# V windows of a local attention built through DRAM in place of transfers within SBUF

### What is the reference?

```python
def local_attention(q, k, v):
    b, h, n, d = q.shape
    w = WINDOW                      # 32
    nw = n // w
    bq = q.reshape(b, h, nw, w, d)
    ...
    def look(t):
        p = jnp.pad(t, ((0, 0), (0, 0), (1, 0), (0, 0), (0, 0)))
        return jnp.concatenate([p[:, :, :nw], p[:, :, 1:]], axis=3)
    bk2, bv2 = (look(bk), look(bv))
    ...
    sim = jnp.einsum('bhwie,bhwje->bhwij', bq, bk2) * QK_SCALE
    sim = jnp.where(mask, -jnp.finfo(sim.dtype).max, sim)
    attn = jax.nn.softmax(sim, -1)
    out = jnp.einsum('bhwij,bhwje->bhwie', attn, bv2)
    return out.reshape(b, h, n, d)
```

### Which lines change?

Each chunk's `Vs` (now laid out chunk by chunk, both head halves together) is written to a DRAM tensor `vspill` in two transfers, one for each 128 tokens. Two transfers, one for each head half, read it back into V2 as windows of 64 rows that overlap by 32; the first chunk of a layer needs four, since it has no window before. The halo copies are gone, the windows stand in V2 in another order, and the waits follow suit.

```diff
--- before.py
+++ after.py
@@ -131,6 +131,17 @@
     }
 
 
+def window_reads(m):
+    return 16 * (2 * (m + 1) + 2 * (m // G + 1))
+
+
+def key_windows(spilled, t0, r):
+
+    src = spilled[t0:t0 + KEYS, r, :]
+    rows, cols = src.ap
+    return bass.AP(src.tensor, src.offset, [rows, [rows[0] * W, C * NW], cols])
+
+
 def program(nc, a):
 
     with ExitStack() as ctx:
@@ -170,7 +181,7 @@
         xl = sb("xl", [P, 2, T], F32R)
         raw = sb("raw", [P, 3 * INNER])
         w1raw = sb("w1raw", [P, 2 * F])
-        Vs = sb("Vs", [P, 2, C, 512])
+        Vs = sb("Vs", [P, C, 2, 512])
         V2 = sb("V2", [P, 2, 4 * C, 512])
         E = sb("E", [P, C, HP, 2, KEYS])
         PT = sb("PT", [P, HP, P])
@@ -235,7 +246,7 @@
             bn_done mv_done rs1_done xn_done xT_done qkv1_done u1_done qk1_done v1_done kv_done kvs_done
             qT_done xsum_done wc_done dn_done nm_done cp_done gt_done dv_done rd_done t1_done t2_done o1_done y1_done x1_done memset_done pool_set sel_done
             tab_in w_in w1_in veca_in wo_in w2_in vecc_in whv_done whk_done whq_done wlv_done wlk_done wlq_done w1h_done w1l_done xa_done xs_done xh_done xl_done
-            vproj_done vs_done v2_in v2_halo k_in qe_in qo_in proj_done sq_done mul_done rot_done norm_done rc_done ln_done r_done
+            vproj_done vs_done v_out v2_in k_in qe_in qo_in proj_done sq_done mul_done rot_done norm_done rc_done ln_done r_done
             rh_done rhl_done rkb_done khat_done k_halo rqt_done rq_done s_done e_done m_done sub_done p_done rs_done
             ri_done pt_done pts_done pn_done o_done ots_done wo_done xb_done cb_done z_act mu_done
             zsq_done var_done zln_done rstd_done zn_done zb_done zh_done zl_done h_done gelu_done hm_done w2_done
@@ -291,30 +302,30 @@
                     e.wait_ge(s["mul_done"], (m - 1) * 16)
                 e.dma_start(rope[:, m % 2, :, :], a["c_rope"][m % G]).then_inc(s["tab_in"], 16)
 
+            def spill(m):
+
+                if m >= G:
+                    e.wait_ge(s["v2_in"], window_reads(m - G + 1))
+                for c in range(C):
+                    e.wait_ge(s["vs_done"], m * 4 + 2 * c + 2)
+                    t0 = m % G * T + c * P
+                    e.dma_start(a["vspill"][t0:t0 + P], Vs[:, c, :, :]).then_inc(s["v_out"], 16)
+
             def windows(m):
 
-                e.wait_ge(s["vs_done"], m * 4 + 4)
-                if m:
-                    e.wait_ge(s["v2_halo"], m * 32)
+                e.wait_ge(s["v_out"], (m + 1) * C * 16)
                 if m >= 2:
                     e.wait_ge(s["o_done"], (m - 1) * C)
+                t0, slot, wins = m % G * T, m % 2, C * NW
+                spilled = a["vspill"].rearrange("(w k) r n -> k w r n", k=W)
                 for r in range(2):
-                    for w in range(NW):
-                        e.dma_start(V2[r * DH + W:(r + 1) * DH, m % 2, C * w:C * w + C, :],
-                                    Vs[w * W:(w + 1) * W, r, :, :]).then_inc(s["v2_in"], 16)
-                    for w in range(NW - 1):
-                        e.dma_start(V2[r * DH:r * DH + W, m % 2, C * w + C:C * w + 2 * C, :],
-                                    Vs[w * W:(w + 1) * W, r, :, :]).then_inc(s["v2_in"], 16)
-                    e.dma_start(V2[r * DH:r * DH + W, m % 2, 1, :], Vs[P - W:P, r, 0, :]).then_inc(s["v2_in"], 16)
-
-            def halo(m):
-
-                e.wait_ge(s["v2_in"], (m + 1) * 256)
-                if m:
-                    e.wait_ge(s["o_done"], (m - 1) * C + 1)
-                for r in range(2):
-                    e.dma_start(V2[r * DH:r * DH + W, 1 - m % 2, 0, :],
-                                V2[r * DH + W:(r + 1) * DH, m % 2, 4 * C - 1, :]).then_inc(s["v2_halo"], 16)
+                    p0, w0 = r * DH, t0 // W
+                    if w0:
+                        both = key_windows(a["vspill"], t0 - W, r)
+                        e.dma_start(V2[p0:p0 + KEYS, slot, :, :], both).then_inc(s["v2_in"], 16)
+                    else:
+                        e.dma_start(V2[p0 + W:p0 + KEYS, slot, :, :], spilled[:, 0:wins, r, :]).then_inc(s["v2_in"], 16)
+                        e.dma_start(V2[p0:p0 + W, slot, 1:wins, :], spilled[:, 0:wins - 1, r, :]).then_inc(s["v2_in"], 16)
 
             def keys(m):
 
@@ -345,6 +356,7 @@
             weights_d(0)
             tables(0)
             tables(1)
+            spill(0)
             windows(0)
             keys(0)
             e.wait_ge(s["x1_done"], G1)
@@ -360,10 +372,10 @@
                 if m == 1:
                     e.wait_ge(s["scratch_out"], 16)
                 if m:
+                    spill(m)
                     windows(m)
                     keys(m)
                 queries(m)
-                halo(m)
                 if g == 0 and l + 1 < DEPTH:
                     weights_a(l + 1)
                 if g == 2 and l + 1 < DEPTH:
@@ -551,7 +563,7 @@
                     if i == 0 and h == 1:
                         e.wait_ge(s["e_done"], n * C + C)
                     if i == 1 and h == HQ - 1:
-                        e.wait_ge(s["v2_in"], n * 256 + 256)
+                        e.wait_ge(s["v2_in"], window_reads(n))
                     if i == 2 and h == 1:
                         e.wait_ge(s["ots_done"], n * 4 + 2)
                     ins = e.transpose(ps[:, (PTB, WO)[i % 2], h * P:(h + 1) * P], E[:, c, i % 2 * HQ + h, :, :], ident[:, :])
@@ -566,7 +578,7 @@
                         for r, h in ((0, h), (1, h + 1), (0, h + 1), (1, h)):
                             rows = slice(r * DH, (r + 1) * DH)
                             ins = mm(ps[h % 2 * DH:(h % 2 + 1) * DH, 2 + r, h // 2 * P + w * W:h // 2 * P + (w + 1) * W],
-                                     V2[rows, n % 2, C * w + c, h * DH:(h + 1) * DH], PT[rows, h, w * W:(w + 1) * W],
+                                     V2[rows, n % 2, NW * c + w, h * DH:(h + 1) * DH], PT[rows, h, w * W:(w + 1) * W],
                                      tile_position=(r * DH, h % 2 * DH))
                 if i % 2:
                     ins.then_inc(s["o_done"], 1)
@@ -1031,10 +1043,10 @@
 
             def a_vs(m, c):
                 if c == 0 and m:
-                    e.wait_ge(s["v2_in"], m * 256)
+                    e.wait_ge(s["v_out"], m * C * 16)
                 for r in range(2):
                     e.wait_ge(s["vproj_done"], m * 4 + 2 * c + r + 1)
-                    act(Vs[:, r, c, :], ps[:, r, :]).then_inc(s["vs_done"], 1)
+                    act(Vs[:, c, r, :], ps[:, r, :]).then_inc(s["vs_done"], 1)
 
             def a_sqy(m, p):
 
@@ -1269,6 +1281,7 @@
            for k, v in arrays.items()}
     aps["out"] = nc.dram_tensor("out_0", (S, D), _mybir.dt.float32, kind="ExternalOutput").ap()
     aps["scratch"] = nc.dram_tensor("scratch", (S, D), _mybir.dt.float32, kind="Internal").ap()
+    aps["vspill"] = nc.dram_tensor("vspill", (S, 2, 512), _mybir.dt.float32, kind="Internal").ap()
     program(nc, aps)
     r = _run(nc, [{"in_" + k: v for k, v in arrays.items()}], core_ids=[0])
     return r.results[0]["out_0"].reshape(1, S, D)
```

### Where does the old version spend its time?

The page is one execution under the profiler, slowest core; times in us unless marked ns, Lnnn a source line. Parts: engine busy times, 40 slices in busy tenths (PEclk is TensorE's granted clock), DMA queues, the critical chain, the costliest instruction groups (busy, mean ns, idle before and its releaser), DMA issues. The chain is left out here.

```text
span 1731.8 us, 76377 instructions
## 1 busy us (share of the span) xinstructions
PE 1566.5 (90%) x33938; PEld 1305.6 (75%) x33938; DVE 1238.6 (72%) x1958; ACT 1151.7 (67%) x2115; POOL 977.4 (56%) x709
## 2 busy tenths in 40 slices
PE   5879999999998999999999899999999999999986
PEld 4557778777777877877777787787778778778765
DVE  7676777677677767767767776776777677677662
ACT  2246676766767767776776777776676677767754
POOL 2145566666556666646665664675566576566541
PEclk9999999999999999999999999999999999999998
DMA  4266765675665567666567656657665666665650
GB/s 131 58 171 142 166 145 135 148 189 138 150 165 136 133 162 193 140 157 154 128 143 205 152 135 148 154 129 189 160 154 134 151 154 142 152 161 125 149 138 25
DMA packets 98569, 253.00 MB, mean 146 GB/s; under 512 B 30016, under 2 KB 36288, under 8 KB 97472
## 3 DMA queue, kind: packets, MB, share of 16 engines
q1 hardware_dynamic: 98240, 248.12, 60.5%
HBM read 44.59 MB, written 2.10 MB: 27 GB/s over the span
## 5 line engine op out<-in xcount | busy, mean ns | idle before, releaser
L790 DVE SCALAR_TENSOR_TENSOR UV<-ps,veca,rope 128x512 f32<-128x512 f32 x768 | 530.7, 744 | 165.3 <-PE ps L383 163.4
L1208 POOL TENSOR_TENSOR KK<-UV 128x512 f32<-128x512 f32 x192 | 241.4, 1278 | 395.7 <-DVE UV L790 392.4
L949 ACT ACTIVATE sq<-ps 128x512 f32<-128x512 f32 (+1 forms) x400 | 228.1, 583 | 267.4 <-PE ps L383 173.9
L1208 POOL TENSOR_TENSOR Qtb<-UV 128x512 f32<-128x512 f32 x192 | 242.9, 1286 | 73.7 <-DVE UV L790 73.7
L383 PEld LDWEIGHTS ps<-PT,V 64*64 64x64 f32 x12288 | 198.3, 135 | 91.0 <-ACT PT L949 58.2
L1213 POOL TENSOR_TENSOR E<-E,mx 128x1024 f32<-128x1024 f32 x96 | 190.8, 1987 | 126.8 <-DVE mx L863 126.8
L383 PE MATMUL ps<-PT,V 64*64 64x32 f32 x12288 | 219.7, 221 | 46.2 <-ACT PT L949 39.2
L383 PE MATMUL ps<-xh,wh 128*128 128x256 f32 x768 | 244.1, 318 | 3.9 <-issue 2.2
L1222 POOL TENSOR_TENSOR E<-E,ri 128x1024 f32<-128x1024 f32 x96 | 182.7, 1903 | 87.2 <-DVE ri L869 81.6
L383 PE MATMUL ps<-xl,wh 128*128 128x256 f32 x768 | 216.9, 282 | 2.1 <-issue 1.9
L383 PE MATMUL ps<-xh,wl 128*128 128x256 f32 x768 | 216.9, 282 | 0.6 <-issue 0.6
(11 more groups left out here) (123 smaller groups left out, 3059.5 us busy)
## 6 DMA issues: line engine op xcount, KB each, us to landing
V<-Vs SPq DMA_DIRECT2D x672, 128.0 KB
KK<-KK SPq DMA_DIRECT2D x384, 128.0 KB
Qtb<-Qtb SPq DMA_DIRECT2D x384, 128.0 KB, 2.4
rope<-in_c_rope SPq DMA_DIRECT2D x48, 512.0 KB, 4.6
raw<-in_Wqkv SPq DMA_DIRECT2D x6, 1536.0 KB, 7.5
V<-Vs SPq DMA_DIRECT2D x96, 64.0 KB
V<-V SPq DMA_DIRECT2D x96, 64.0 KB, 2.0
wo<-in_Wo SPq DMA_DIRECT2D x6, 512.0 KB
```

The lines of the kernel that those rows point to most:

```text
L790: e.scalar_tensor_tensor(UV[:, p % 2, slot, :].rearrange("p (i t) -> p i t", i=2), ps[:, half, :].rearrange("p (i t) -> p i t", i=2), veca ...
L949: return e.activation(out, in_, f, **kw)
L1208: e.tensor_tensor(dst, u, v, op).then_inc(s["rot_done"], 1)
```

### What were the times without the change?

| | |
|---|---|
| time, median of 3 runs | 1728.42 us |
| span of the profiled execution | 1731.8 us |
| the single runs (the profiled execution was not timed apart from them) | 1735.97, 1727.76 and 1728.42 us |
| TensorE matmul busy | 1566.5 us, 90% |
| TensorE weight load busy | 1305.6 us, 75% |
| VectorE busy | 1238.6 us, 72% |
| ScalarE busy | 1151.7 us, 67% |
| GpSimd busy | 977.4 us, 56% |
| main DMA queue | 248.12 MB in 98240 packets, 60.5% of 16 engines' span |
| transfers that build V2 | 672 and 96 from `Vs`, 96 within V2 |

### What happened to the run time?

Run time went up by 14.7%.

The kernel with the change took 1981.13 us (median of four runs, 1973.06 to 2001.23) against 1731.23 us for the kernel before (the median moved with a fourth run), a ratio of 1.1467 with a 95% interval from 1.1402 to 1.1533. It is slower by some 250 us, 5 us for each of 48 stages.

The account below looks back on a forecast made before the run. The prediction took TensorE and the chain feeding it to bound the kernel. Removed issues became idle time and the DRAM trip was hidden, so the path's sum was zero: 1728.4 us before, 1728 us after, range 1715 to 1749 us.

Parts of the forecast that it names:

- the queue of transfers has time to spare in front of the keys: SyncE's queue before the rotated keys: idle in all 48 stages, 273.8 us in sum, waiting for VectorE's normalised keys.
- taking 14 issues away gives nothing: SyncE's queue: 18 issues removed less 4 replacing them, some 8 us a stage, only become more idle time before the keys.
- TensorE's loss to late queries stays: TensorE's waits for queries: 24.3 us in 27 waits, unchanged because keys and queries leave at the same moments.
- The landing times: V's DRAM trip in the stage shown: writes in DRAM at about 954 us, V2 whole at about 964, keys at 967.87.
- The sum on the path is zero: Whole kernel: the added DRAM trip fits before V2's use in the next stage; 1728.4 us before, 1728 us after.
- The way named for a slower kernel: DMA engines carry 3 MB a stage, not 2; late reads delay keys, queries: 1 us a stage, 1776 us; slower 0.22.

### Why was the prediction wrong?

The main cause of the slowdown is that TensorE ran out of instructions. They reach it in 16 KB packets, 256 instructions each, over the same DMA engines that move V, and transfers of 512 KB and 1 MB, two of each in a stage, kept these packets waiting. TensorE's matmuls stood 213.4 us for no reason that a semaphore explains, against 22.0 us before, and the granted clock was at its 1.2 GHz level behind 53 of the 71 stops over 1 us, where the same matmul takes 0.41 us in place of 0.28; the same 33938 matmuls took 112.7 us more. What shows it: all 71 stops stand at the first instruction of a packet that had landed 1.2 to 1.7 us before; with V2 filled by two transfers of 1 MB a stage within SBUF, without any DRAM (one block of V repeated in place of the windows), the kernel took 1.1338 times as long as before; and with all of V still going through DRAM, but read back in 16 transfers of 128 KB, the ratio fell from 1.1467 to 1.0413.

The Trainium skill, DMA: Bandwidth & Descriptors, section "Queues, rings and completion order", says that each DMA engine takes turns between the queue rows it has work for, and "drains a whole packet" of descriptors from one row before it switches. By that rule an instruction packet would wait for a run of the data queue's descriptors but not for all of them. The traces agree in so far as TensorE's matmuls stand longer the longer the reads are (61.7, 115.3, 177.5 and 213.4 us in sum at 128, 256, 512 KB and 1 MB); how many descriptors an instruction packet waits for, no run here shows.

Point by point:

- That the queue of transfers has time to spare in front of the keys, and that taking 14 issues away gives nothing, was right. The spare time grew from 273.8 to 555.8 us and bought nothing.
- That TensorE's loss to late queries stays was about right: the weight loads waited 24.3 us for them before and 17.2 us after.
- The landing times were right in size for the writes and too short for the reads, at no cost. The writes were to be in DRAM at about 954 us, some 7 us after the table's issue; the reads could be issued at 954.87 us, 7.4 us after the first write. The two reads together were put at 10 us: one of them took a median 10.7 us, but the pair landed a median 13.4 us after the first was issued. TensorE's wait for V2 was still no more than 1.9 us in the whole run.
- The step that failed is "The sum on the path is zero". It counted who waits for V, keys and queries, and left out the one user of the DMA engines that the program doesn't name, and with it what its delay costs: 191 us more of unexplained idle time and the slower clock behind it. The page before had this user in its third part (q8, instruction, 266 packets), and the waits of the kernel before had 22.0 us of matmul idle time put down to "issue".
- The way named for a slower kernel, reads that run into the keys' issue at 1 us a stage and 1776 us, was the wrong victim and too small. In 39 of the 48 stages the keys left after the reads had landed (968.48 and 974.73 us in the stage shown). In the other 9 the reads did run into them, but TensorE's waits for queries were fewer than before. The 154.9 us of added idle time are 3.2 us a stage, and the slower clock adds another 2.3 us a stage (112.7 / 48).

The clock's part is a consequence and not a cause of its own. Beyond the start phase the kernel with the change has 57 stretches at half clock, 337 us in sum, and 53 of them begin during an unexplained idle time over 1 us or within 2 us of its end; the kernel before has 6, 32 us in sum. The Trainium skill, TensorE: Matmul & The Clock Gate, part 1, says that activity is what releases the throttle; the trace agrees: 1.00 over 19 us in which TensorE was busy for 17.80, 0.51 in the 12.5 us behind a stop of 3.1 us.

What stays open: whether the length of one transfer or all the work queued ahead is what holds an instruction packet up, since both grew together in the runs. With the reads cut to 256 KB, issued faster than they are moved, 43 stops over 1 us were left, which speaks for the queued work. And a cut to 128 KB of both writes and reads left the kernel at 1787.10 us, because 24 issues a stage make the queries late; whether a build with short transfers and fewer bytes would pass the kernel before was not tried.

### What carries over to other kernels?

Before many small transfers are merged into a few large ones in a kernel whose TensorE has tens of thousands of instructions, look at the instruction queue's row and at the idle time put down to "issue": the instructions share the DMA engines, and the small transfers, issued no faster than they are moved, were leaving them room (16 transfers of 128 KB held the DMA engines at some 0.8 of full in the kernel before and 0.6 as reads from DRAM, two of 1 MB at 1.0). A transfer nobody waits for can still stop an engine. An idle time in the middle of matmuls that follow each other without a wait is the sign of it, and a slower granted clock behind it can cost more than half as much again (112.7 us beside 191 us here).

### What did the runs show of the hardware?

- A 16 KB instruction packet is moved in about 1.1 us and TensorE starts again 1.2 to 1.7 us after its end, in every one of the 71 stops of the kernel with the change and the 62 of the one with long transfers within SBUF. Each of these stops stands in front of the first of a packet's 256 instructions.
- An instruction packet started a median 0.9 us after TensorE had begun the one before it in the kernel before, and a median 4.6 us, at most 8.2 us, in front of the 71 stops.
- The DMA engines' mean share of the span, 60.5% before and 60.6% after, was blind to all of this; so was the traffic, 248.12 MB in the kernel before and 248.08 MB in one that took 1966.37 us.
- A stop of 3.1 us in TensorE was followed by 12.5 us in which the same matmul took 0.41 us in place of 0.28.
